# Attention and routed experts in one block: 17 expert slots of the first 24 token tiles ahead of the last batch's end and routing

**Profile.** How to read it: one execution, slowest core, us unless ns; L and a number is a source line. 1 busy time by engine, 2 the same in 40 slices (tenths; PEclk the granted TensorE clock), 3 DMA queues, 4 the chain that set the end, 5 groups by cost and what they waited for, 6 DMA issues and landing times. The chain is left out here.

```text
span 767.3 us, 21196 instructions
## 1 busy us (share of the span) xinstructions
PE 667.8 (87%) x7438; PEld 424.3 (55%) x7438; DVE 591.8 (77%) x1183; ACT 518.3 (68%) x1061; POOL 481.4 (63%) x635
## 2 busy tenths in 40 slices
PE   6766989989999998999989887674999999999993
PEld 5332434445454554545545443454787878788772
DVE  6677888988989888898888865457677777777774
ACT  2434989889998989989889888632444444444441
POOL 3522576888888898888888778823153544444331
PEclk8897999999999999999999999965999999999997
DMA  8103423234544545535434345358566651323000
GB/s 266 42 8 54 134 80 116 91 132 127 146 135 125 154 131 135 149 97 139 138 124 129 117 153 156 117 226 347 182 200 209 193 162 51 103 73 101 22 20 0
DMA packets 61363, 97.49 MB, mean 127 GB/s; under 512 B 8404, under 2 KB 42317, under 8 KB 60752
## 3 DMA queue, kind: packets, MB, share of 16 engines
q1 hardware_dynamic: 56272, 79.36, 34.0%
q0 software_dynamic: 4992, 16.79, 6.9%
HBM read 69.47 MB, written 34.51 MB: 136 GB/s over the span
## 5 line engine op out<-in xcount | busy, mean ns | idle before, releaser
L1189 DVE TENSOR_REDUCE q_aug<-ps_max 128x2 f16<-128x768 f32 (+2 forms) x192 | 200.6, 1045 | 19.4 <-PE ps_max L677 19.4
L974 ACT ACTIVATE prob<-ps_sc 128x1024 f32<-128x1024 f32 (+1 forms) x192 | 170.0, 885 | 33.7 <-PE ps_sc L704 32.9
L1529 PE MATMUL ps_h<-tok_t,w_all 128*128 128x128 f16 x1872 | 156.2, 220 | 0.5 <-DVE tok_t L1704 0.3
L1529 PEld LDWEIGHTS ps_h<-tok_t,w_all 128*128 x1872 | 131.1, 98 | 41.3 <-issue 1.8
L1599 ACT ACTIVATE hid<-ps_h,b_t 128x128 f32<-128x128 f32 x312 | 89.2, 368 | 95.5 <-PE ps_h L1529 95.5
L1446 POOL DMA_INDIRECT slot_mem<-row_dram,token x39 | 55.4, 1420 | 121.1 <-DVE y L1739 100.8
L440 POOL TENSOR_SCALAR_AFFINE_SELECT prob<-prob 128x512 f32<-128x512 f32 x128 | 85.1, 665 | 55.3 <-ACT prob L974 53.9
L1542 PE MATMUL ps_y<-w_all,hid_parts 128*128 x312 | 118.0, 379 | 2.0 <-DVE hid_parts L1714 1.9
L717 PE MATMUL ps_pv<-prob,v_sb 128*32 128x512 f32 (+3 forms) x1024 | 89.0, 442 | 0.6 <-POOL prob L440 0.5
L488 POOL TENSOR_TENSOR halves<-raw,halves 128x512 f16<-128x512 f32 x64 | 74.5, 1165 | 22.8 <-ACT raw L988 22.8
L1544 PE MATMUL ps_y<-w_all,hid_parts 128*128 x312 | 85.1, 273 | 0.0
(11 more groups left out here) (265 smaller groups left out, 1366.6 us busy)
## 6 DMA issues: line engine op xcount, KB each, us to landing
raw<-w SPq DMA_DIRECT2D x64, 256.0 KB, 3.0
w_dram<-halves SPq DMA_DIRECT2D x64, 256.0 KB, 3.2
w_all<-w_dram SPq DMA_DIRECT2D x20, 512.0 KB, 4.8
row_dram<-rows SPq DMA_DIRECT2D x32, 256.0 KB, 3.3
w_all<-w_dram SPq DMA_DIRECT2D x3, 2048.0 KB, 13.2
mod_rows<-mods_dram SPq DMA_DIRECT2D x16, 256.0 KB, 7.2
row_dram<-mods_dram SPq DMA_DIRECT2D x32, 128.0 KB, 4.7
xs<-x SPq DMA_DIRECT2D x24, 128.0 KB, 3.1
```

What stands on the lines that cost most here:

```text
L974: nc.scalar.activation(p_kb[:, :, first * L:(first + n) * L], ps_sc[:, :, 0:n * L], ACT.Exp, scale=SCALE).then_inc(exp_done, 1)
L1189: nc.vector.tensor_reduce(dst, ps_max[:, :, 0:n * L].rearrange("p j (m l) -> p j m l", m=n), AX.X, ALU.max).then_inc(max_done, 1)
L1529: last = mm(o, w[:, :, k, f, :][:, bass.ds(e, 1), :].rearrange("p e m -> p (e m)"), tok_t[:, j % 2, piece, k, :], start=(n == 0 and f % HF ...
```

**Starting point.**

| what | value |
|---|---|
| time before, median of 3 runs | 772.04 us (770.53 to 772.38) |
| span of the profiled execution | 767.3 us |
| TensorE busy | 667.8 us (87%) |
| VectorE busy | 591.8 us (77%) |
| ScalarE busy | 518.3 us (68%) |
| GpSimd busy | 481.4 us (63%) |
| TensorE busy, 520 to 530 us | 3.48 of 10 us, granted clock 0.50 |
| TensorE busy, 530 to 540 us | 8.58 of 10 us, granted clock 0.68 |
| TensorE busy, 600 to 650 us | 50.00 of 50 us, granted clock 1.00 |
| VectorE busy, 600 to 650 us | 37.68 of 50 us |
| weight pieces of 512 KB back to SBUF | 20 issues, 4.8 us each to landing |

**Computes.**

```python
x = L0_attn_x                                     # (8, 512, 256), 16 heads of 16
mod = (_silu(L0_c) @ L0_wmod).reshape(8, 6, 1, -1)
sa, ca, ga, sb, cb, gb = (mod[:, 0], mod[:, 1], mod[:, 2], mod[:, 3], mod[:, 4], mod[:, 5])
...
h = _layernorm(x, axis=-1) * (1 + ca) + sa
x = x + ga * _L0_attn_ref(h, ...)                 # causal, with rotary positions
h = _layernorm(x, axis=-1) * (1 + cb) + sb
x = x + gb * _L0_ffn_ref(h, ...)
...
# _L0_ffn_ref: 4096 tokens, 8 experts, F = 1024
logits = t @ switch_w + switch_b
route_prob = jax.nn.softmax(logits, axis=-1)
route_prob_max = jnp.max(route_prob, axis=-1)
routes = jnp.argmax(route_prob, axis=-1)
for e in range(n_experts):
    h = jax.nn.gelu(t @ w1[e] + b1[e])
    y = h @ w2[e] + b2[e]
    out = jnp.where((routes == e)[:, None], y, out)
out = out * route_prob_max[:, None]
```

**Modification.** The two blocks become one, with one plan of SBUF: each expert's weights have a home of their own, and attention's buffers are laid into those homes, so that an expert is loaded when the buffers in its home are done with (`home_free`). The tokens are routed in two waves. In the last five attention units (U from FAST = 27) the first EARLY = 24 tiles are ranked; their full chunks of 128 tokens to one expert fill WAVE_A = 17 slots. Tokens of these tiles that are left over, and those of the last 8 tiles, fill WAVE_B = 22 slots, so there are 39 as before. Three experts are loaded during attention's last units and five behind it. The last batch's output projection, residual, normalisation, logits and the second routing are put between the expert products of slots 0 to 13. The probability of a token's expert no longer goes through products: it is stored as a column of the token's row and comes with the gather. The ring of gathered slots has 5 buffers instead of 6, the products by constants ahead of the routing (`WARM_EARLY`, `WARM_LATE`) are gone, and the stores of the last four tiles' rows stand behind the expert loads in SyncE's queue.

```diff
-ROW = 3 * D
+AT_P = 3 * D
+ROW = AT_P + 4
 AT_X1, AT_GATE = D, 2 * D
-P_SCALE = 1024.0
-NB = 6
-NB_FIRST = 4
+NB = 5
 LAG = 7
 STORE_LAG = 6
 WARM = 56
 AHEAD = 3
 CHUNKS = 4
-WARM_EARLY = 6
-WARM_LATE = 60
 PIECE = F // 2
 X_AT = 1
+EARLY = 24
+WAVE_A = EARLY - E + 1
+WAVE_B = NSLOT_T - 1 - WAVE_A
+FAST = NT - LEAD
+FAR = 64.0
...
+            def load_weights(e, n):
+                half = 2 * KC * F // (CHUNKS // 2)
+                cols = slice(n % (CHUNKS // 2) * half, n % (CHUNKS // 2) * half + half)
+                sp.dma_start(w_all[:, e, n // (CHUNKS // 2), cols], w_dram[e, :, n // (CHUNKS // 2), cols]).then_inc(w_in[e], 16)
+            def load_expert(e):
+                for n in range(CHUNKS):
+                    ge(sp, w_in[e], 16 * n)
+                    load_weights(e, n)
+                sp.wait_ge(w_in[e], 16 * CHUNKS)
+                sp.sem_inc(w_ready, 1)
+            def home_free(e):
+                if e == 0:
+                    sp.wait_ge(hi_done, 2 * NT)
+                    sp.wait_ge(lo_done, 2 * NT)
+                    sp.wait_ge(h_low, NT)
+                if e == 1:
+                    sp.wait_ge(sc_ps, NSHOT * (NU - QT))
+                if e == 2:
+                    sp.wait_ge(pv_ps, NU - QT)
+                if e == 3:
+                    sp.wait_ge(sc_ps, NSHOT * NU)
+                if e == 4:
+                    sp.wait_ge(pv_ps, NU)
+                if e == 5:
+                    for m in range(2):
+                        sp.wait_ge(w_stored[m], 16 * NU)
+                if e == 6:
+                    sp.wait_ge(o_ps, NT - QT)
+                    sp.wait_ge(den_ps, NU - 1)
+                    sp.wait_ge(h_done, NT - QT)
+                    sp.wait_ge(wo_scaled, KC * B)
+                if e == 7:
+                    sp.wait_ge(const_added, NT)
+                    sp.wait_ge(b1_ps, 1)
+                    sp.wait_ge(logit_tp, B - 1)
+            def store_p(lo, hi, n):
+                sp.wait_ge(p_found, n)
+                sp.dma_start(row_dram[lo * P:hi * P, AT_P:ROW].rearrange("(t p) c -> p t c", p=P),
+                             p_rows[:, lo:hi, :], allow_slow_non_contiguous=True).then_inc(p_stored, 16)
...
+                if U > FAST:
+                    n = 3 * (U - FAST - 1)
+                    home_free(n // CHUNKS)
+                    load_weights(n // CHUNKS, n % CHUNKS)
...
+                if U > FAST:
+                    for n in range(3 * (U - FAST - 1) + 1, 3 * (U - FAST)):
+                        home_free(n // CHUNKS)
+                        load_weights(n // CHUNKS, n % CHUNKS)
+                if U == FAST + 1:
+                    sp.wait_ge(b2_scaled, 1)
+                    sp.dma_start(b2_dram, b2_nat[:, :]).then_inc(b2_saved, 16)
+                    store_p(0, EARLY - QT, 1)
+                if U == FAST + 3:
+                    store_p(EARLY - QT, EARLY, 2)
+            for X in range(NT - STORE_LAG, NT - QT):
                 store_rows(X)
+            for e in range(AHEAD):
+                sp.wait_ge(w_in[e], 16 * CHUNKS)
+                sp.sem_inc(w_ready, 1)
             for m in range(2):
-                sp.wait_ge(rows_stored[m], 16 * (NT // 2))
-                sp.wait_ge(w_stored[m], 16 * NU)
-            sp.wait_ge(gate_rows_saved, 16 * NT)
+                sp.wait_ge(rows_stored[m], tile_stores(NT - QT - 2))
+            sp.wait_ge(b2_saved, 16)
+            sp.dma_start(b2_rows.rearrange("p e d -> p (e d)"), b2_dram.rearrange("e d -> (e d)").partition_broadcast(P)).then_inc(b2_spread, 16)
+            for e in range(AHEAD, E):
+                home_free(e)
+                load_expert(e)
+            for X in range(NT - QT, NT):
+                store_rows(X)
+            store_p(EARLY, NT, 3)
...
+            def fetch(j):
+                known = (EARLY if j < WAVE_A else NT) * P
+                nc.gpsimd.indirect_dma_start(slots[:, j % NB, :], None, row_dram[0:known, :], of_slots(token, j),
+                                             bounds_check=known - 1, oob_is_err=False).then_inc(slot_loaded[j % NB], 16)
...
+            U = FAST + 4
+            low_piece(2 * U - 1)
+            row_modulate(27)
+            clear_future(U, 0)
+            add_const(28)
+            clear_future(U, 1)
+            low_piece(2 * U)
+            gate_weights(B - 1, 1)
+            clear_future(U, 2)
+            pool.wait_ge(pv_ps, NU - 1)
+            for m in range(2):
+                pool.wait_ge(rows_stored[m], tile_stores(EARLY - 2))
+            pool.wait_ge(gate_rows_saved, 16 * NT)
+            pool.wait_ge(p_stored, 32)
+            pool.wait_ge(routed, 1)
+            fetch(0)
+            clear_future(U, 3)
+            for j in range(1, NB):
+                fetch(j)
+            low_piece(2 * NU - 1)
             for X in range(NT - QT + 1, NT):
                 add_const(X)
-            low_piece(2 * NU - 1)
-            row_modulate(NT - QT - 2)
-            first = NT - QT
-            row_power(first - 1)
-            row_modulate(first - 1)
-            row_power(first)
-            row_power(first + 1)
-            row_modulate(first)
-            row_power(first + 2)
-            row_modulate(first + 1)
-            row_power(first + 3)
+            def tail_modulate(Y):
+                h = rows[:, 1, Y % QT, 0:D]
+                pool.wait_ge(hat_done, Y + 1)
+                nc.gpsimd.tensor_tensor(h, h, mods[1][:, 0, :], ALU.mult).then_inc(scaled_done, 1)
+                pool.wait_ge(scaled_done, Y + 1)
+                nc.gpsimd.tensor_tensor(h, h, mods[1][:, 1, :], ALU.add).then_inc(h_done, 1)
+            for j in range(NJ):
+                pool.wait_ge(y_kept, j + 1)
+                if j + NB == WAVE_A:
+                    for m in range(2):
+                        pool.wait_ge(rows_stored[m], tile_stores(NT - 2))
+                    pool.wait_ge(p_stored, 48)
+                    pool.wait_ge(routed, 4)
+                if j + NB < NJ:
+                    fetch(j + NB)
+                nc.gpsimd.indirect_dma_start(out_rows, of_slots(token, j), y[:, j % 2, :], None, bounds_check=NT * P - 1,
+                                             oob_is_err=False).then_inc(y_stored[j % 2], 16)
+                if j == 0:
+                    pool.wait_ge(row_var, NT - QT + 1)
+                    nc.gpsimd.tensor_tensor(tail_rstd[:, :], tail_eps[:, :], neg_half[:, :].to_broadcast([P, QT]), ALU.pow).then_inc(row_rs, 1)
+                if j == 1:
+                    pool.wait_ge(mods_loaded[1], 16 * (B // 2))
+                    tail_modulate(28)
+                    tail_modulate(29)
+                if j == 2:
+                    tail_modulate(30)
+                    tail_modulate(31)
+                if j == 9:
+                    pool.wait_ge(tile_known, 2)
+                    nc.gpsimd.tensor_tensor(parts_b[:, :, 0, :], in_tile_b, tile_no[:, :, None].to_broadcast([P, NT, WAVE_B]),
+                                            ALU.mult).then_inc(part_tile, 1)
+            pool.wait_ge(y_stored[0], 16 * ((NJ + 1) // 2))
+            pool.wait_ge(y_stored[1], 16 * (NJ // 2))
...
+            def find_tokens(wave, ps, table, tiles, width):
+                pe.wait_ge(part_tile, wave)
+                pe.wait_ge(part_row, wave)
+                for T in range(tiles):
+                    done = mm(ps[:, 0:2 * width].rearrange("p (a j) -> p a j", a=2), in_row(T), table[:, T, :, :],
+                              start=(T == 0), stop=(T == tiles - 1))
+                done.then_inc(token_ps, 1)
...
+            for U in range(FAST, NU):
+                V = U + 1
+                at = U - FAST
+                for s in range(NSHOT):
+                    if V < NU:
+                        max_scores(V, s)
+                    scores(U, s)
+                    if s == 0:
+                        weigh(U - 1, 2)
+                        weigh(U - 1, 3)
+                        if at == 1:
+                            pe.wait_ge(b1_in, 16)
+                            pe.wait_ge(kt_kept, NT)
+                            nc.tensor.transpose(hi_half[:, 0:E * F // P], b1_nat[:, :], ident[0:E * F // P, 0:E * F // P]).then_inc(b1_ps, 1)
+                    if s == 1:
+                        pe.wait_ge(att_kept, (23, 24, 26, 28, 28)[at])
+                        pe.wait_ge(att_done, U - 1)
+                        h_transposes((20, 21, 23, 24, 26)[at], ps_nd)
+                    if s == 2:
+                        pe.wait_ge(htr_kept, (21, 22, 24, 25, 27)[at])
+                        tokens_first(U - 1)
+                        if at == 0:
+                            pe.wait_ge(x1_done, 22)
+                            project_out(22, ps_b[:, :])
+                        if at == 2:
+                            pe.wait_ge(x1_done, 25)
+                            project_out(25, ps_b[:, :])
+                            logit_products(5, ps_a)
+                        if at == 3:
```

(267 more changed lines are left out.)

989 lines of the change are left out of this document (518 added, 471 removed).

**After the run.** New time over old: 1.034, so slower.

The changed kernel took 797.11 us (median of 4, 795.37 to 800.26), the kernel before, run beside it, 772.11 us (median of 4). The ratio is 1.034, with a 95% interval of 1.0316 to 1.0365: slower by 3.4%, where 755 us and a gain of 2.2% were forecast.

What follows compares the result with a forecast made beforehand. The prediction took a 47 us hole between attention's last value product and the experts' first product as the bound. 47 - 8 - 13 - 4 - 5 = 17 us saved gave 755 us, range 743 to 769.

Steps and rivals of the forecast that it cites:

- The seam: Between the two routing waves: 5 us of waiting, as the last rows' store queues behind 20 weight pieces (96 us).
- Attention's end: Last attention units: VectorE's added routing of the first 24 tiles should stretch them by about 4 us.
- Behind attention: Between attention and first expert product: about 8 us stay, for first gather (5.5 us), transposes and first copy.
- The moved work: TensorE between expert products: output projection 3.8 us, transposes some 4, late ranks, token products and logits 5; 13 us.
- the hole between the stages: From attention's last value product (487.9 us) to the first expert product (534.8): 47 us, to be removed for 17 slots.
- The way to the other side: Last rows' store and second routing 15 us late, first tokens another 10, clock slow after pauses: about 778 us; slower 0.08.

**Why the prediction was wrong.**

**The main cause.** The changed kernel is 3.4% slower mainly because TensorE stands still for 28.5 us, from 591.1 to 619.6 us, in slot 10 of 39 (counted from 0). VectorE may not write the second wave's slot mask until the last batch's rows are stored, because the mask lies over them; and their store is issued at 611.9 us, behind 20 weight pieces that SyncE sends one by one from 521.9 us on. Three changes, each made alone to the changed kernel, show it. With the stores placed after expert 4 the kernel took 775.8 us instead of 797.1; with the mask in another buffer, and the stores as late as ever, 775.9 us; with two pieces on their way instead of one, and neither the order nor the buffer touched, 771.1 us, which is the time of the kernel before (ratio 1.0008, 0.9988 to 1.0027).

**The seam, put at 5 us: 28.5 us, the step that failed most.** The prediction saw the store behind the pieces, but set it against the wrong reader. It took the gather of slot 17, issued when the 13th slot ends, as the first that needs the stores. In the diff two things wait for them, and the first is VectorE in slot 10, at 588.2 us, nearly three slots ahead of the 13th slot's end and without a ring of buffers in between. The forecast of when the pieces end, 96 us, came out near: they ended 98 us after the first product, as they began 8 us behind it and then took 90. When only the gather had to wait, with the mask in another buffer, TensorE lost 8.2 us, close to the 5 that were put down.

**Attention's end, put at 4 us: 20.8 us, the second step that failed.** The seam alone does not explain the miss: without its wait the kernel still took 775.8 us, no gain at all. The last value product moved from 487.9 to 508.7 us. 3.5 us of this were there before the early routing began (the division of unit 25's sums at 426.5 instead of 423.0 us), and 7.8 us at unit 29's (477.8 instead of 470.0). The larger part fell in the last two units. The division of unit 30's sums, before and after:

```profile
481.32 0.42 DVE L1198 TENSOR_TENSOR att<-ps_nd,recip 128x256 f32<-128x256 f32 x1
```

```profile
497.40 0.43 DVE L1812 TENSOR_TENSOR att<-ps_nd,recip 128x256 f32<-128x256 f32 x1
```

Ahead of the second VectorE runs maxima, masks and small steps without a pause from 474 to 497.8 us, most of them 0.2 to 1.7 us long, each behind the one before. The prediction gave its 4 us no such sum. TensorE's token products stand ahead of attention's last scores, and the first gather ahead of its last value products: the wait for that gather alone was 7.1 us, and the gather had itself waited about 2 us for a store of probabilities after its token numbers were known. With the stores placed earlier, and the three row masks of the first wave written three times instead of once, the first expert product came 6.3 us later than with the earlier stores alone, so VectorE's chain holds up the start as soon as it grows. How much a shorter chain would give back no run shows, since that store stands right behind it, and how the rest of the 20.8 us divides between VectorE, GpSimd and the order of TensorE's work stays open.

**Behind attention, put at 8 us: 5.0 us.** The size was near, but partly by luck. The prediction meant the first gather, the transposes and the first copy; the gather's wait had moved ahead of the last value products and is within the 20.8 us. What stood behind attention was mostly the signal that the weights are there, by way of ScalarE. With the stores placed earlier, and experts 0 and 1 signalled earlier as well, this wait fell from 5.2 to 1.0 us. That alone bought nothing (775.6 against 775.8 us), as the products then met the last expert's weights at the same moment.

**The moved work, put at 13 us: 14.3 us.** TensorE's busy time in the experts' stage rose from 218.5 to 232.8 us. Some 3 us of this are the same products at a lower clock (an estimate: the kinds of products that both kernels have take 379.4 us, added up, against 374.2 before, and they overlap), so the moved work itself is about 11 us.

**What was not in the sum.** Among the expert products TensorE had 9.6 us more of short waits than before. And the two waves change when weights are needed: in order of experts the eighth was not wanted before the last slots, with two waves it is wanted at slot 16. With the stores out of the way this showed as a wait of 7.3 us for expert 7. With experts 0 and 1 signalled earlier and two pieces of expert 3 sent ahead of the wait for stores as well, it went: 768.3 us, 0.34% faster than the kernel before (0.12% to 0.56%). So the hole between the stages could be cut, but only a small gain was had in the forms tried: of 47 us, 26 stay as a longer attention and the wait behind it, and 14 come back as busy time. In all the terms measured 5.0 + 14.3 + 20.8 + 28.5 + 9.6 = 78.2 us against the 46.9 us of the old hole, where the prediction had 30.

**The way to the other side.** The prediction named late stores, a late second routing and a slow clock as the strongest way to be slower, and priced it at 778 us. The late stores came, by another reader, and the price was 19 us too low. The clock did fall: TensorE ran at the lower level of 1.2 GHz (granted clock 0.50) for 4.4 us behind each of the two pauses, and a wide down product took 0.63 us and then 0.38.

```profile
513.63:518.00 4.37, 4.37 (x35) 4.09 (x36) 1.11 (x3) 0.51 (x2) 0.00 (x0) 0.50 0.83 285
...
619.60:624.00 4.40, 4.40 (x26) 3.06 (x27) 3.98 (x8) 0.28 (x1) 1.73 (x2) 0.50 0.01 2
624.00:630.00 6.00, 6.00 (x72) 4.76 (x70) 4.80 (x9) 2.71 (x10) 2.41 (x3) 0.99 0.31 93
```

At half clock each such stretch costs some 2 us (an estimate: half of 4.4); the standstill is the cost.

**On the pace of the pieces.** With one piece of 512 KB at a time the 20 took 90 us (521.9 to 611.8), 4.5 us each; with two at a time the same bytes took 60 us (516.4 to 576.6). The Trainium skill, in "DMA: Bandwidth & Descriptors" (Anatomy of one DMA — SWDGE (gpsimd) path), says of GpSimd's path that every DMA has a fixed cost of about 2.0 us, mostly the wait for completion, beside its bytes at 436 GB/s. By that figure a piece would take 3.2 us (an estimate from that page); this trace has 4.2 us as the median to landing, on SyncE's path and next to gathers and stores, and the measurement decides. The gain from a second piece in flight agrees with a large part that is waiting and not transfer.

**What to carry to other kernels.**

When a stage is moved ahead, list every wait on each semaphore that comes late, not only the obvious reader: a buffer laid over another's memory is a reader too, and it has no ring in front of it. A queue that issues in order hands the delay of its slowest batch to every small store behind it; put the store that others wait for ahead, or let more than one transfer be on its way: a second piece in flight gave back 26 of 797 us here. And ask of a new order when the last of the big inputs is first wanted: a start that comes earlier is worth nothing if the inputs still end at the same time, as one run showed: its first product came 5.4 us earlier and its time was the same.

**What the runs showed of the hardware.**

- Two transfers of 512 KB on their way at once took 5.4 us each to landing (median) where one alone took 4.2 us; the 20 of them went from 86.5 to 54.8 us of issue time, beside gathers of about 4.5 us.
- After a pause of 28.5 us TensorE ran at the lower clock for its first 4.4 us of work (the same product 0.63 us, then 0.38 us), and then at full. After a wait of only 2.0 us, at 554.5 us, the clock fell too: 0.50 from 556 to 558 us, and full again from 559.5.

```profile
554.47 0.63 PE L1327 MATMUL ps_b<-ident,rows 128*128 128x128 f32 x4 [1.98 <-POOL rows L816]
```

```profile
556.00:558.00 2.00, 2.00 (x13) 1.43 (x12) 1.10 (x3) 0.83 (x4) 0.86 (x1) 0.50 0.86 246
...
559.50:561.00 1.50, 1.50 (x21) 1.24 (x22) 0.62 (x2) 0.55 (x3) 0.44 (x1) 1.00 0.08 33
```
